# A GNN layer with an expert FFN: time features through 128-wide transposes and a block-diagonal matmul, gate rows in f32r over 128 rows

**Trace summary.** One profiled execution on the slowest core, in us unless ns is written; L12 is line 12 of the kernel. 1 busy time (PEld: TensorE's weight loads), 2 busy tenths in 40 slices (PEclk: granted clock), 3 DMA queues, 4 the chain that ended last, 5 costly groups with the idle time before them and its releaser, 6 DMA issues.

```text
span 2654.1 us, 76848 instructions
## 1 busy us (share of the span) xinstructions
PE 2282.2 (86%) x28773; PEld 1867.9 (70%) x28773; DVE 1817.2 (68%) x5487; ACT 1332.2 (50%) x2834; POOL 1155.2 (44%) x944
## 2 busy tenths in 40 slices
PE   5767776788888888888898988978887999999999
PEld 2655655577777777778887878868776676666666
DVE  9756584466876566778766666659996656656655
ACT  2756666666666666666666566520002433434433
POOL 0765676666666656666666566630001111111110
PEclk6888897898999989999999999989998999999999
DMA  2363433545555445455555555547772111111111
GB/s 75 107 158 102 120 117 108 157 151 159 157 170 162 150 155 159 129 178 174 183 175 178 174 175 179 173 153 216 209 208 76 54 36 54 53 37 54 42 49 33
DMA packets 244429, 345.06 MB, mean 130 GB/s; under 512 B 34526, under 2 KB 218516, under 8 KB 243352
## 3 DMA queue, kind: packets, MB, share of 16 engines
q1 hardware_dynamic: 201252, 228.82, 29.7%
q0 software_dynamic: 42576, 110.49, 12.5%
q10 hardware_dynamic: 234, 0.85, 0.1%
HBM read 200.75 MB, written 186.38 MB: 146 GB/s over the span
## 4 chain that ended last, share of the span: by engine, by line
PE 67%; issue 8%; ACT 7%; another core or an unknown queue 6%; DVE 6%; DMA 3%; DVEq 1%; POOL 0%; SPq 0%; ACTq 0%; POOLq 0%
PE moved L611 15%; PE bank L640 13%; PE bank L727 8%; PE bank L597 7%; PE moved L740 6%; PE bank L615 5%; DMA arena<-table 3%; ACT arena L1379 2%; ACT arena L1385 2%; PE bank L735 2%; PE bank L813 2%; PE bank L624 2%; PE bank L769 2%; DVEq L1034 1%
## 5 line engine op out<-in xcount | busy, mean ns | idle before, releaser
L1574 POOL DMA_INDIRECT table<-arena x832 | 1031.4, 1240 | 674.5 <-ACT arena L1385 397.2
L1385 ACT ACTIVATE arena<-moved 128x588 bf16<-128x588 f32 x832 | 545.1, 662 | 285.4 <-PE moved L611 155.4
L611 PE MATMUL moved<-arena 128*128 128x196 bf16 x4992 | 624.4, 263 | 37.5 <-ACT arena L1385 23.8
L611 PEld LDWEIGHTS moved<-arena 128*128 128x128 f16 x4992 | 470.7, 102 | 137.3 <-ACT arena L1385 48.1
L1379 ACT ACTIVATE arena<-bank 128x512 f32<-128x512 f32 x624 | 372.7, 597 | 310.1 <-remote 119.9
L1051 DVE TENSOR_TENSOR sums<-sums,bank 128x130 f32 x912 | 259.6, 285 | 364.8 <-PE bank L640 271.4
L1127 DVE TENSOR_TENSOR arena<-arena 128x3072 f16<-128x3072 f16 x208 | 364.8, 1754 | 169.7 <-PE moved L611 93.3
L640 PE MATMUL bank<-arena,w_all 128*128 128x65 bf16 x8208 | 334.0, 196 | 52.3 <-issue 36.4
L640 PE MATMUL bank<-arena 128*128 128x65 bf16 x8208 | 331.8, 195 | 54.2 <-issue 32.0
L640 PEld LDWEIGHTS bank<-arena 128*128 128x128 bf16 x8208 | 301.1, 99 | 69.5 <-issue 48.1
L640 PEld LDWEIGHTS bank<-arena,w_all 128*128 128x128 bf16 x8208 | 302.4, 99 | 66.6 <-issue 52.4
(11 more groups left out here) (227 smaller groups left out, 2973.8 us busy)
## 6 DMA issues: line engine op xcount, KB each, us to landing
arena<-table SPq DMA_DIRECT2D x304, 441.0 KB
arena<-in_attr SPq DMA_DIRECT2D x208, 144.0 KB
table<-arena POOLq DMA_INDIRECT x832
x_ln<-arena SPq DMA_DIRECT2D x98, 128.0 KB
arena<-in_x SPq DMA_DIRECT2D x97, 128.0 KB
arena<-x_ln SPq DMA_DIRECT2D x24, 512.0 KB, 4.6
out_rows<-arena SPq DMA_DIRECT2D x24, 512.0 KB, 3.2
fused_node<-arena SPq DMA_DIRECT2D x98, 32.0 KB
```

Source lines behind the costliest of these rows:

```text
L611: mm = e.matmul(moved8[:, 4 * (n % 2) + h, 0:PW], slot_hot[s % NSLOT][:, t, h * P:(h + 1) * P], upper(s, 0, PW)[:, t, :], start=j == 0, st ...
L1385: e.activation(row_buf[n % NROWS], moved8[:, 4 * (n % 2):4 * (n % 2) + 3, 0:PW], ACT.Copy).then_inc(s_rows, 1)
L1574: e.indirect_dma_start(out=tables[k], out_offset=bass.IndirectOffsetOnAxis(ap=dest[s % NDEST][:, a:a + 1], axis=0), in_=row_buf[n % NROWS] ...
```

**Timings so far.**

| | before |
|---|---|
| median of 3 runs | 2651.64 us (2641.2 to 2663.86) |
| profiled execution, its time / span | 2655.94 / 2654.1 us |
| busy over the span: PE / PEld / DVE / ACT / POOL | 86% / 70% / 68% / 50% / 44% |
| chain that ended last, share of PE | 67% |
| window 2010 to 2040 us: PE busy, granted clock | 18.83 of 30 us, 0.60 |
| window 2300 to 2400 us: PE / PEld / DVE / ACT busy | 100.00 / 68.83 / 61.93 / 40.71 us |
| windows of 100 us from 2100 to 2600: PE busy, granted clock | 100.00 us in each, 0.97 to 0.98 |

**Task.**

```python
x = x + gnn(layernorm(x), edge_index, edge_attr)      # 12500 x 256 nodes, 200000 edges used through src
x = x + ffn(layernorm(x))

# gnn
node_feat = relu(x @ W_down.T + b_down)               # 256 -> 64
time_feat = relu(edge_attr @ W_time.T + b_time)       # 32 -> 64
node_time_feat = segment_sum(time_feat, src) / max(counts, 1)
fused = relu(concat([node_feat, node_time_feat]) @ W_fusion.T + b_fusion)
return x + fused @ W_up.T + b_up

# ffn
shared = three-layer MLP (256 -> 256 -> 128 -> 256)
all_out = four expert MLPs (256 -> 128 -> 64 -> 256)
gates = softmax(x @ gW + gb)                          # top 2 of 4, softmax of the two
return shared + sum of the two chosen experts, weighted
```

**Change tried.**

- The four transposes of one tile each become two of two tiles each, from 128 columns to 128 rows; `ntf` is stored so that tiles t and t+2 lie side by side.
- `wf_time` becomes a block-diagonal 128 by 128 matrix, and one matmul over 128 rows takes the place of the two.
- The transposed gates, the spread matrix and the bias rows become f32r over 128 rows in place of bf16 over 45; the rows from 45 on are zero. They are cleared once on VectorE.

```diff
-        "wf_time": (a, (a,))
+        "wf_time": (2 * a, (2 * a,))
...
-        b3_bf = sb("b3_bf", [S, OUT], bf16)
-        spread_bf = sb("spread_bf", [S, E_ // 2, P], bf16)
+        b3_r = sb("b3_r", [P, OUT], f32r)
+        spread_r = sb("spread_r", [P, E_ // 2, P], f32r)
+        w5_t = sb("w5_t", [P, TN * P], f32r)[:]
...
-        ARENA = 34880
+        ARENA = 33980
...
-        ntf_t = carve([TN * P], f32, A)
+        ntf_t = carve([TN * P // 2], f32)
...
-        w5_t = carve([TN * P], bf16, S)
...
-                    for t in range(nt[g]):
-                        mm = e.transpose(bank[BS][0:A, t * P:(t + 1) * P], ntf[:, t, :], ident[:])
+                    for q in range(2):
+                        mm = e.transpose(bank[BS][:, q * P:(q + 1) * P], ntf[:, 2 * q:2 * q + 2, :].rearrange("p h a -> p (h a)"), ident[:])
...
-                    for half_group in range(nt[g] // 2):
-                        mm = e.matmul(bank[BS][half_group * A:(half_group + 1) * A, 0:2 * P], wf_time, ntf_t[:, half_group * 2 * P:(half_group + 1) * 2 * P], start=True, stop=True)
-                    mm.then_inc(s_fuse_ps, 1)
+                    e.matmul(bank[BS][:, 0:2 * P], wf_time, ntf_t[:, 0:2 * P], start=True, stop=True).then_inc(s_fuse_ps, 1)
...
-                    e.matmul(bank[BG][:, 0:w], spread_bf[:, 0, :], w5_t[:, 0:w], start=True, stop=True).then_inc(s_spread, 1)
+                    e.matmul(bank[BG][:, 0:w], spread_r[:, 0, :], w5_t[:, 0:w], start=True, stop=True).then_inc(s_spread, 1)
...
-                    final(h, w5_t, b3_bf[:], False, False)
+                    final(h, w5_t, b3_r[:], False, False)
...
-                    e.matmul(bank[BG][:, 0:w], spread_bf[:, 1, :], w5_t[:, 0:w], start=True, stop=True).then_inc(s_spread, 1)
+                    e.matmul(bank[BG][:, 0:w], spread_r[:, 1, :], w5_t[:, 0:w], start=True, stop=True).then_inc(s_spread, 1)
...
+            e.tensor_scalar(b3_r[:], iota_row[:, 0:1].to_broadcast([P, OUT]), 0.0, None, ALU.mult)
+            e.tensor_scalar(spread_r[:].rearrange("p q c -> p (q c)"), iota_row[:, 0:1].to_broadcast([P, E_ // 2 * P]), 0.0, None, ALU.mult).then_inc(s_const, 1)
...
-                e.tensor_tensor(ntf[:, 0:n, :], s3[:, :, 0:A], b3d(rcnt[:, 0:n], n, A), ALU.mult).then_inc(s_mean, 1)
+                side = ntf.rearrange("p (q h) a -> p h q a", h=2)[:, 0:n // 2, :, :]
+                of_tile = rcnt[:, 0:n].rearrange("p (h q) -> p h q", q=2).unsqueeze(3).to_broadcast([P, n // 2, 2, A])
+                e.tensor_tensor(side, s3[:, :, 0:A].rearrange("p (h q) a -> p h q a", q=2), of_tile, ALU.mult).then_inc(s_mean, 1)
...
+            e.tensor_scalar(w5_t, iota_row[:, 0:1].to_broadcast([P, TN * P]), 0.0, None, ALU.mult).then_inc(s_w5_rows, 1)
...
-                    e.activation(ntf_t[:, 0:w], bank[BS][0:A, 0:w], ACT.Copy).then_inc(s_ntf_t, 1)
+                    e.activation(ntf_t, bank[BS][:, 0:2 * P], ACT.Copy).then_inc(s_ntf_t, 1)
...
-                    e.activation(w5_t[:, 0:n * P], bank[BG][0:S, 0:n * P], ACT.Copy).then_inc(s_w5_t, 1)
+                    if h == 0:
+                        e.wait_ge(s_w5_rows, 1)
+                    e.activation(w5_t[0:S, 0:n * P], bank[BG][0:S, 0:n * P], ACT.Copy).then_inc(s_w5_t, 1)
```

More of the change, by code:

```diff
@@ L19, in weight_columns @@
     return {
-        "wd": (P, (k, a)), "wt": (3 * ed + 1, (3 * a,)), "wf_node": (2 * a, (2 * a,)), "wf_time": (a, (a,)), "wu": (2 * a, (d,)), "b_u": (P, (d,)),
+        "wd": (P, (k, a)), "wt": (3 * ed + 1, (3 * a,)), "wf_node": (2 * a, (2 * a,)), "wf_time": (2 * a, (2 * a,)), "wu": (2 * a, (d,)), "b_u": (P, (d,)),
         "w1": (P, (k, sh1)), "we1": (P, (e, k, h1)), "w2": (P, (k, sh2)), "w3": (P, (out,)), "we2": (P, (e, h2)),
@@ L117, in gnn_ffn @@
         s_down, s_nf_a, s_fuse_a, s_fused_a = sem("s_down"), sem("s_nf_a"), sem("s_fuse_a"), sem("s_fused_a")
-        s_minus_half, s_w5_zero, s_w5_one, s_xs_up = sem("s_minus_half"), sem("s_w5_zero"), sem("s_w5_one"), sem("s_xs_up")
+        s_minus_half, s_w5_zero, s_w5_one, s_xs_up, s_w5_rows = sem("s_minus_half"), sem("s_w5_zero"), sem("s_w5_one"), sem("s_xs_up"), sem("s_w5_rows")
         s_mean, s_ntf_ps, s_ntf_t, s_fuse_ps = sem("s_mean"), sem("s_ntf_ps"), sem("s_ntf_t"), sem("s_fuse_ps")
@@ L1180, in vector_program @@
                     e.wait_ge(s_lo_all, 2)
-                    e.tensor_copy(spread_bf[:], views["spread"])
+                    e.wait_ge(s_const, 4)
+                    e.tensor_copy(spread_r[0:S], views["spread"])
                     e.tensor_copy(b3_high, b3).then_inc(s_b3, 1)
@@ L1192, in vector_program @@
                     e.wait_ge(s_b3, 6)
-                    e.scalar_tensor_tensor(b3_bf[:], b3_rest, b3_part[:, 2:3], b3_sum, ALU.mult, ALU.add).then_inc(s_b3, 1)
+                    e.scalar_tensor_tensor(b3_r[0:S], b3_rest, b3_part[:, 2:3], b3_sum, ALU.mult, ALU.add).then_inc(s_b3, 1)
                 if step in w1_pieces_at:
@@ L1487, in scalar_program @@
                 if light:
-                    w = nt[g] * P
                     e.wait_ge(s_ntf_ps, g + 1)
@@ L1655 @@
     wf_node = np.zeros((2, down, 2, down), np.float32)
+    wf_time = np.zeros((2, down, 2, down), np.float32)
     for i in range(2):
         wf_node[i, :, i] = a[g + "W_fusion"].T[:down]
+        wf_time[i, :, i] = a[g + "W_fusion"].T[down:]
     parts = {
         "wd": by_partition(a[g + "W_down"].T), "wt": wt,
-        "wf_node": wf_node.reshape(2 * down, 2 * down), "wf_time": a[g + "W_fusion"].T[len(a[g + "b_down"]):],
+        "wf_node": wf_node.reshape(2 * down, 2 * down), "wf_time": wf_time.reshape(2 * down, 2 * down),
         "wu": np.tile(a[g + "W_up"].T, (2, 1)), "b_u": np.broadcast_to(a[g + "b_up"], (P, d)),
```

**Predicted.** The prediction took TensorE to bound the kernel from 2040 us on. Savings of 0.7 us a group over 25 groups, 17.5 us, against about 1 us for clearing, led to a forecast of 2635 us, range 2618 to 2650.

**Outcome.** The edit saved 1.5% of the run time.

| | before | after |
|---|---|---|
| median of 10 runs beside each other | 2647.14 us | 2606.49 us |
| ratio, 95% interval | | 0.9847 (0.9815 to 0.988) |
| profiled execution, its time / span | 2655.94 / 2654.1 us | 2609.19 / 2607.4 us |
| busy over the span: PE / DVE / ACT | 86% / 68% / 50% | 86% / 70% / 51% |
| chain that ended last, share of PE | 67% | 65% |

The kernel became 1.5% faster, by 40.7 us. The two profiled spans lie 46.7 us apart. Of this 36.2 us lies between the first and the last of the time-feature transposes, 1.1 us behind, and 9.5 us in the edge phase ahead. The edge phase moves as much without the change: in the eight profiled executions of this study, which do the same work there but for the clearing of the new rows, the first transposes start between 1987.7 and 2013.2 us.

What follows compares the result with a forecast made beforehand.

Steps and rivals of the forecast that it cites:

- TensorE alone sets the end from 2040 us: Node phase: TensorE is busy every microsecond of 2100 to 2600, so removed matmuls shorten the end unless another engine lags.
- The time features: Per four-tile group: wider transposes save 0.21 us, one f32 matmul for two 64 by 64 ones saves 0.3 us.
- The rows: Spreads and bias at 128 rows: about 0.1 us from each spread's neighbour, next to nothing from bias, 0.2 us together.
- the strongest case against: f32r weights load slower, four bias matmuls take 0.23 us each, spreads gain nothing, excess stays; end near 2655 us.
- The clock: TensorE's granted clock in the 2100 to 2600 us windows, noted as 0.97 to 0.98, with no saving assigned.
- The clearing of the new rows: At the start and the turn to the node phase: clearing adds about 1 us.

**Why the prediction was right in its direction and wrong in its size.**

The forecast was 2635 us (2618 to 2650), 17.5 us saved in 25 groups. Measured were 2606.49 us, 40.7 us saved, outside the range. The main cause of the measured gain has two parts that the traces show: the node loop's ordinary turn fell from 24.57 to 23.65 us, 21 us in all, and nine drops of TensorE's clock to half, 14.75 us in all, are gone.

**That TensorE alone sets the end from 2040 us: right.** It is busy in 100 of 100 us in the windows before and after, and a turn became shorter by what its matmuls became cheaper: 0.93 us added up at five places, 0.92 us from turn to turn.

**The time features, 0.51 us a group expected: right, a little small.** Two 128-wide transposes with the expert matmul behind them take 0.45 us in place of 0.68, and the block-diagonal matmul with both neighbours 0.90 in place of 1.25: 0.58 us. With this part alone a turn took 24.00 us. The split inside was off: the two transposes start only 0.13 us ahead of the expert matmul behind them, where 0.24 was forecast, and that expert matmul still takes 0.32 us, where its excess over 0.23 was to go.

**The rows, 0.2 us expected, with about 0.1 for each spread and next to nothing for the bias: the term was too small and set at the wrong place.** The first spread saves 0.08 us, the second nothing, and the bias 0.27 us, which is 0.35 us in all. The four bias matmuls themselves became dearer (0.66 for 0.54 us from their first start to that of the passes behind them). That goes towards the strongest case against, by which f32r weights load slower and each bias matmul takes 0.23 us; but 0.66 for four is 0.17 each, and the bias starts 1.54 us behind the start of the eight f32 passes ahead of it, in place of 1.82. The cost of the bias lay in its neighbours: f32r bias matmuls cut to 45 rows take 4.31 us with them, over 128 rows 3.92; in bf16 it is 4.19 and 3.90. The Trainium skill, "TensorEngine Tiling (Array Packing)", Key Properties, states that changing the tiling mode drains TensorE; that the price goes with the 45 rows more than with the type is what one would see if they make a change of mode, but no run here shows the mode itself.

**The clock, noted as 0.97 to 0.98 and given no term in the sum: this step failed, and it made most of the miss.** The mean hid two levels. Before, nine turns held some 3.4 us at a granted clock of 0.50, just behind the sixteen four-column gate matmuls, and lasted 26.2 us in place of 24.57. After, the clock is 1.00 throughout the full turns. Without these 14.75 us the kernel would have ended near 2621 us, an estimate, inside the range. The shorter turn gave some 4 us more than forecast, and the forecast set out from a median of 2651.64 us, 4.5 above the one measured beside the changed kernel. Two numbers of the profile before told of it, the mean below 1.00 and the two kinds of turn. The strongest case against, 2655 us, didn't come about.

What removed the drops is the 128 rows. With spread and bias over 128 rows, no drop was seen in the full turns of four kernels: after; the rows changed alone; after lengthened to 24.56 us a turn; bf16 over 128 rows. With a 45-row matmul ahead of the gate matmuls, drops came in all four: nine before, two with the time features changed alone, six with f32r over 45 rows, three with only that one matmul cut. So neither the type nor the shorter turn explains it, and the one spread ahead of the gate matmuls suffices to bring drops back. The Trainium skill, "TensorE: Matmul & The Clock Gate", What's actually happening, describes a gate with two levels that follows how busy TensorE has been; the two levels agree with the granted clock of 0.50 and 1.00 here. The same page of the Trainium skill, HAM oscillation, puts the drops of another kernel down to waits for transfers between bursts of matmuls; here the records show TensorE busy in 6.00 of 6 us ahead of a drop, with a DMA share of 0.00, so that account does not fit these drops, and the measurement decides.

Open stays why the number varies (nine, two, six, three), as each was counted in one profiled execution. Drops came every second or third turn before and mostly every fourth with f32r over 45 rows, so the time of a turn may set how many there are (with the spread and bias left as they were, turns of 24.57 us had nine and turns of 24.00 us two); no run tests that by itself. Open too is whether the rows themselves count or the stretch of spread and gate matmuls, which takes 2.12 to 2.24 us in the kernels with drops and 2.04 us in the four without; taken up to the expert matmul behind the next eight passes, the place has the same 3.86 to 3.87 us in all eight, in turns without a drop. The medians are a coarse witness: for the seven changed kernels they lie up to some 8 us, to either side, from what the profiled loops give, and for the one lengthened to the turn of before, where only the drops should count, the gain was 7.3 us and not 14.75. And 9.5 us of the two profiles' difference lies in the edge phase, whose end scatters over 25.5 us in eight executions; the medians, 40.7 us apart, leave some 3.4 us for it (40.7 less 36.2 and 1.1).

The clearing of the new rows, put at about 1 us, is below that scatter and was not seen apart.

**What to carry to other kernels.**

A mean granted clock of 0.97 may be a full clock with drops in it: look at the lengths of the loop's turns and the clock in windows of a microsecond, and price the drops (here 1.64 us each) beside the matmuls. A matmul over fewer rows amid full ones can cost at its neighbours what its own starts don't show (four bias matmuls over 45 rows 0.67 us and with both neighbours 4.31, over 128 rows 0.66 and 3.92), so zero rows that fill it up are worth trying, and in whichever type is cheapest: over 128 rows, bf16 gave a turn of 23.53 us and f32r 23.65. Read what a matmul costs between unchanged neighbours, as the modelled starts shift time from one to the other.

**What the runs showed of the hardware that was not expected.**

- The granted clock fell to 0.50 for some 3.4 us with TensorE busy in the records of the 6 us ahead (the ends are modelled), behind a 45-row matmul and sixteen four-column ones; with 128 rows it was not seen to fall there.
- With the time features changed, a turn with spread and bias in f32r over 45 rows took 24.34 us, against 24.00 in bf16 over 45 and 23.65 in f32r over 128: f32r over few rows is the dearest of the three.
- A single f32r spread of 512 columns over 128 rows takes 0.34 us from start to start behind 64-wide matmuls, over 45 rows 0.42 to 0.43.
